# Recommendation tower with a CIN: pairs of fields shared anew between VectorE and GpSimd, and one more bank per tile on ScalarE in tiles 2 to 7

### What does this kernel compute?

```python
def _cin_layer(x0, xk, W, b):
    return relu(einsum('bhd,bmd,shm->bsd', xk, x0, W) + b[None, :, None])

e  = stack([tbl_f[ids[:, f]] for f in range(39)], axis=1)   # 2048 x 39 x 16, float32
x1 = _cin_layer(e, e, W1, b1)                               # 2048 x 128 x 16
x2 = _cin_layer(e, x1, W2, b2)                              # 2048 x 128 x 16
z  = concatenate([x1.sum(-1), x2.sum(-1)], axis=-1)         # sums over d
h  = relu(concatenate([z, dense_ctx], 1) @ W_top1 + b_top1) # 272 -> 512
h  = relu(h @ W_top2 + b_top2)                              # 512 -> 256
y  = h @ W_top3                                             # 256 -> 1
```

### What does the change do?

For chunks 2 to 4 VectorE makes pair groups 0 to 4 and GpSimd groups 5 and 6, issued after the second gather of the chunk before; for chunk 5 VectorE makes groups 0 to 2 and GpSimd the rest. Tiles 2 to 7 have three chained and seven wide banks in place of four and six, in a period of 12 places. The sum over d of an even tile is issued one tile later, beside that of the odd one. The turning of x0 for chunk 0 (TensorE) and its copy (ScalarE) come after the first layer's contraction and relu.

```diff
@@ -54,6 +54,17 @@
 FIRST = 5
+def by_vector(q):
+    return list(range(KT if q < 2 else 5 if q < FIRST else 3 if q == FIRST else 0))
+def by_pool(q):
+    return [e for e in range(KT) if e not in by_vector(q)]
 BANK = 4
@@ -61,8 +72,10 @@
 NB = len(FIELD0) - 1
 CHAIN = [0, 1, 2, 3]
 WIDE = [4, 5, 6, 7, 8, 9]
-NF = sum(FIELD0[n + 1] - FIELD0[n] for n in CHAIN)
-NW = len(WIDE)
+EARLY = range(2, 8)
+EARLY_CHAIN = [0, 1, 2]
+EARLY_WIDE = [3, 4, 5, 6, 7, 8, 9]
 LAST_CHAIN = [0, 1, 2, 3, 4, 5]
 LAST_WIDE = [6, 7, 8, 9]
@@ -76,24 +89,35 @@
 PERIOD = "WCWWCWCWCW"
+EARLY_PERIOD = "WCWWCWWCWWCW"
 LAST_PERIOD = [4, 6, 7, 5, 8, 9]
 def chain_of(t):
-    return CHAIN if t < NT - 1 else LAST_CHAIN
+    return EARLY_CHAIN if t in EARLY else CHAIN if t < NT - 1 else LAST_CHAIN
 def wide_of(t):
-    return WIDE if t < NT - 1 else LAST_WIDE
+    return EARLY_WIDE if t in EARLY else WIDE if t < NT - 1 else LAST_WIDE
+def fields_of(t, n):
+    return sum(FIELD0[i + 1] - FIELD0[i] for i in chain_of(t) if i < n)
+FIELDS0 = [sum(fields_of(i, NB) for i in range(t)) for t in range(NT + 1)]
+WIDES0 = [sum(len(wide_of(i)) for i in range(t)) for t in range(NT + 1)]
 SLOTS = []
 SLOT0 = []
 for p in range(NT):
     SLOT0.append(len(SLOTS))
-    chain = [(p, n) for n in CHAIN]
-    wide = [(p - 1, n) for n in WIDE] if p > 0 else []
-    for kind in PERIOD:
+    chain = [(p, n) for n in chain_of(p) if n in CHAIN]
+    wide = [(p - 1, n) for n in wide_of(p - 1)] if p > 0 else []
+    for kind in EARLY_PERIOD if p in EARLY or p - 1 in EARLY else PERIOD:
         of = chain if kind == "C" else wide
         if of:
             SLOTS.append(of.pop(0))
@@ -141,7 +165,8 @@
 FIRST_ORDER, FIRST_AT = [0, 1, 2, 3, 4, 5, 6], [6, 10, 14, 18, 22, 26, 30]
 SPLIT_ORDER, SPLIT_AT = [0, 2, 1, 3, 4, 5, 6], [9, 11, 14, 17, 24, 27, 30]
 HIGH_AT = [9, 17]
-PAIRS_IN = [[0, 1, 2], [3, 4], [5, 6], []]
+VECTOR_AT = [0, 3, 6]
+PAIRS_IN = [[3, 4], [5], [6], []]
 HEAD = 3
@@ -183,10 +208,14 @@
         return first + (after - first) * k // STEPS
     if q + 1 < FIRST:
-        for e in range(KT):
+        for e in by_pool(q + 1):
+            plan("pool_multiply_between", TILE0[q], (q + 1, e))
+        for e in by_vector(q + 1):
             plan("multiply", NEXT_MULTIPLY_AT[e] if q == 0 else at((MULTIPLY_AT if q == 1 else AHEAD_MULTIPLY_AT)[e]), (q + 1, e))
     else:
         ahead, lists = (0, PAIRS_IN) if q + 1 == FIRST else (1, SPREAD_PAIRS_IN)
+        for e in by_vector(q + 1):
+            plan("multiply", at(VECTOR_AT[e]), (q + 1, e))
         for i, some in enumerate(lists):
             for e in some:
                 plan("pool_multiply", TILE0[q] + i - ahead, (q + 1, e))
@@ -207,7 +236,8 @@
 for t in range(NT):
     plan("relu_x2", min(SLOT0[min(t + 3, NT + 1)], NS), t)
-    plan("sum_x2", min(SLOT0[min(t + 3, NT + 1)] + 4, NS), t)
+    plan("sum_x2", min(SLOT0[min(t + 3 + (1 - t % 2 if t < KNOWN_TILES - 1 else 0), NT + 1)] + 4, NS), t)
 for m, at in enumerate(LAYER1_AT):
     plan("layer1_z1", at, m)
@@ -366,29 +396,35 @@
         def chunks_of_rows(n):
             return sum(r < n for r in ROW0)
-        def wait_pairs(eng, q, n):
-            if q < FIRST:
-                eng.wait_ge(first_pair_set, q * KT + n)
+        def wait_pair(eng, q, e):
+            if e in by_vector(q):
+                eng.wait_ge(first_pair_set, sum(len(by_vector(i)) for i in range(q)) + by_vector(q).index(e) + 1)
             else:
-                eng.wait_ge(pair_set, (q - FIRST) * KT + n)
+                eng.wait_ge(pair_set, sum(len(by_pool(i)) for i in range(q)) + by_pool(q).index(e) + 1)
+        def wait_all_pairs(eng, q):
+            if by_vector(q):
+                wait_pair(eng, q, by_vector(q)[-1])
+            if by_pool(q):
+                wait_pair(eng, q, by_pool(q)[-1])
...
@@ -464,13 +500,17 @@
                     if p < PACED:
                         pool.wait_ge(bank_full, SLOT0[p] + (i if p == 0 else 2 * i) + 1)
                     gather(c, c + 1)
+                    if i == 1:
+                        for q, e in due("pool_multiply_between", p):
+                            multiply(q, e)
             def multiply(q, e):
                 u, n = q % 2, cols(q)
                 f, g = EDGES[e]
-                if e == 0:
-                    pool.wait_ge(fac_in[u][f], 16 * loads(q))
+                if e == by_pool(q)[0]:
+                    for i in range(g):
+                        pool.wait_ge(fac_in[u][i], 16 * loads(q))
                     pool.wait_ge(x1_sum, q)
                 pool.wait_ge(fac_in[u][g], 16 * loads(q))
                 pool.tensor_tensor(pair[:, e, 0:n], fac[:, u, g, 0:n], fac[:, u, f, 0:n],
...
@@ -590,10 +630,10 @@
                 high_w2(i)
             for g in range(KEPT):
                 keep_tile(g)
-            keep_x0(0)
             high_w2(EARLY_PIECES)
             act.wait_ge(b1_in, 16)
             relu_x1(0)
+            keep_x0(0)
             for i in range(EARLY_PIECES + 1, PIECES):
                 high_w2(i)
@@ -607,7 +647,7 @@
                     for h, e in enumerate(HALVES):
                         act.copy(w1h[:, h, :], w1c[:, e, :]).then_inc(w1_high, 1)
                 if n in wide_of(t):
-                    if n == WIDE[0] and t == TILE0[CHUNK_OF[t]]:
+                    if n == wide_of(t)[0] and t == TILE0[CHUNK_OF[t]]:
                         act.wait_ge(x0_set, CHUNK_OF[t] + 1)
                     act.wait_ge(bank_full, s + 1)
                     for b in range(LANES):
...
@@ -937,10 +977,10 @@
                     mm = pe.matmul(ps[0:KR, g, j * each:(j + 1) * each], pick[:, g, j, :], emb[:, 0:each], start=True,
                                    stop=True)
                 mm.then_inc(picked, 1)
-            turn_x0(0)
             pe.wait_ge(w1_sum, 1)
             for e in order_of(0):
                 contract(0, e)
+            turn_x0(0)
             turns = 1
             for s in range(NS):
                 t, n = SLOTS[s]
```

More of the change, by code:

```diff
@@ L367, in chunks_of_rows @@
             return sum(r < n for r in ROW0)
-        def wait_pairs(eng, q, n):
-            if q < FIRST:
-                eng.wait_ge(first_pair_set, q * KT + n)
-            else:
-                eng.wait_ge(pair_set, (q - FIRST) * KT + n)
+        def wait_pair(eng, q, e):
+            if e in by_vector(q):
+                eng.wait_ge(first_pair_set, sum(len(by_vector(i)) for i in range(q)) + by_vector(q).index(e) + 1)
+            else:
+                eng.wait_ge(pair_set, sum(len(by_pool(i)) for i in range(q)) + by_pool(q).index(e) + 1)
[4 more added lines that the diff above has]
+                wait_pair(eng, q, by_pool(q)[-1])
         def chain_step(t, n, b):
-            return t * NF + FIELD0[n] - FIELD0[CHAIN[0]] + b
+            return FIELDS0[t] + fields_of(t, n) + b
         def wide_step(t, n):
-            return t * NW + wide_of(t).index(n)
+            return WIDES0[t] + wide_of(t).index(n)
         def wides_before(t, n):
@@ L386, in wides_before @@
             some = sum(i in wide_of(t) for i in order[:order.index(n)])
-            return t * NW + some if some else 0
+            return WIDES0[t] + some if some else 0
         def chains_before(t, n):
             order = [SLOTS[s][1] for s in ADD_ORDER if SLOTS[s][0] == t]
-            return t * NF + sum(FIELD0[i + 1] - FIELD0[i] for i in order[:order.index(n)] if i in chain_of(t))
+            return FIELDS0[t] + sum(FIELD0[i + 1] - FIELD0[i] for i in order[:order.index(n)] if i in chain_of(t))
         def shifted(q, g):
@@ L434, in _ @@
                 if q >= 2:
-                    wait_pairs(sp, q - 2, KT)
+                    wait_all_pairs(sp, q - 2)
                 wait(sp, x0_turned, q - 1)
@@ L487, in sum_lanes @@
                 own = lanes[:, t % SETS, :, :]
-                pool.wait_ge(added, (t + 1) * NW)
+                pool.wait_ge(added, WIDES0[t + 1])
                 pool.tensor_tensor(own[:, 0:2, :], own[:, 0:2, :], own[:, 2:4, :], ALU.add).then_inc(halved, 1)
@@ L528, in high_pair @@
                 n = cols(q)
-                wait_pairs(act, q, e + 1)
+                wait_pair(act, q, e)
                 act.copy(pair_high[:, HALVES.index(e), 0:n], pair[:, e, 0:n]).then_inc(pair_high_set, 1)
@@ L579, in load_groups @@
                 if q >= 2:
-                    wait_pairs(act, q - 2, KT)
+                    wait_all_pairs(act, q - 2)
                 for g in SHARED_GROUPS:
@@ L728, in add_wide @@
                 dve.wait_ge(scaled, (wide_step(t, n) + 1) * LANES)
-                if n == WIDE[0] or t == NT - 1:
+                if n == wide_of(t)[0] or t == NT - 1:
                     dve.wait_ge(chained, chains_before(t, n))
-                if n != WIDE[0]:
+                if n != wide_of(t)[0]:
                     dve.wait_ge(added, wide_step(t, n))
@@ L781, in _ @@
             own = lanes[:, (NT - 1) % SETS, :, :]
-            dve.wait_ge(added, (NT - 1) * NW + len(LAST_WIDE))
```

(3 more changed lines are left out.)

### What did one profiled run look like?

One profiled execution on the slowest core, in us unless ns is written; L12 is line 12 of the kernel. 1 busy time (PEld: TensorE's weight loads), 2 busy tenths in 40 slices (PEclk: granted clock), 3 DMA queues, 4 the chain that ended last, 5 costly groups with the idle time before them and its releaser, 6 DMA issues.

```text
span 325.4 us, 5089 instructions; the slowest of 8 cores (321.4 to 325.4 us)
## 1 busy us (share of the span) xinstructions
PE 310.5 (95%) x1358; PEld 232.5 (71%) x1358; DVE 284.5 (87%) x756; ACT 239.4 (74%) x848; POOL 189.6 (58%) x204
## 2 busy tenths in 40 slices
PE   8968979998998999899999999999999999999997
PEld 3546657786666677677777778687777776788786
DVE  3449989999998988899889898999999988999992
ACT  1236467877667877797888787978797889888971
POOL 6836765567654988978858895878273531111110
PEclk9999999999999999999999999999999999999999
DMA  6453123115018302300150015000500000000000
GB/s 161 109 179 88 28 72 78 22 26 162 5 31 235 100 5 67 116 3 5 27 156 3 7 23 159 3 7 6 164 13 0 2 2 0 0 1 3 0 0 2
DMA packets 14588, 16.82 MB, mean 52 GB/s; under 512 B 4342, under 2 KB 9557, under 8 KB 14559
## 3 DMA queue, kind: packets, MB, share of 16 engines
q1 hardware_dynamic: 11159, 15.32, 16.1%
q0 software_dynamic: 2880, 0.69, 2.7%
q10 hardware_dynamic: 520, 0.48, 0.6%
HBM read 15.21 MB, written 1.26 MB: 51 GB/s over the span
## 4 chain that ended last, share of the span: by engine, by line
PE 71%; DVE 19%; issue 5%; ACT 3%; POOL 0%; DVEq 0%; another core or an unknown queue 0%; POOLq 0%; ACTq 0%
PE ps L911 18%; PE ps L918 16%; PE ps L912 16%; PE ps L843 10%; DVE lanes L721 9%; DVE lanes L733 7%; PE ps L924 4%; ACT ps L616 2%; PE ps L878 1%; DVE pair L646 1%; PE ps L855 1%; PE ps L869 1%; PE ps L838 1%; PE ps L825 1%; PE ps L840 1%
## 5 line engine op out<-in xcount | busy, mean ns | idle before, releaser
L616 ACT ACTIVATE ps<-ps,x 128x128 f32<-128x128 f32 x760 | 209.1, 364 | 56.6 <-PE ps L918 46.5
L911 PE MATMUL ps<-w2h,x1h 128*128 128x512 f32 (+1 forms) x320 | 146.0, 456 | 5.7 <-DVE lanes L733 3.2
L733 DVE TENSOR_TENSOR lanes<-ps,lanes 128x512 f32<-128x512 f32 x190 | 130.3, 686 | 12.6 <-ACT ps L616 7.9
L918 PE MATMUL ps<-w2h,x1l 128*128 128x512 f32 (+1 forms) x320 | 123.7, 388 | 0.8 <-DVE x1l L670 0.4
L912 PE MATMUL ps<-w2l,x1h 128*128 128x512 f32 (+1 forms) x320 | 123.6, 386 | 0.0
L458 POOL DMA_INDIRECT emb<-table,rows x90 | 94.0, 1045 | 32.5 <-issue 20.8
L721 DVE SCALAR_TENSOR_TENSOR lanes<-ps,x,lanes 128x128 f32<-128x128 f32 x360 | 101.5, 345 | 3.6 <-PE ps L918 2.6
L911 PEld LDWEIGHTS ps<-w2h,x1h 128*128 128x128 f32 x320 | 60.2, 188 | 32.0 <-DVE lanes L733 10.7
L912 PEld LDWEIGHTS ps<-w2l,x1h 128*128 128x128 f32 x320 | 60.4, 189 | 15.3 <-issue 7.7
L489 POOL TENSOR_TENSOR lanes<-lanes 128x256 f32<-128x256 f32 x31 | 23.3, 750 | 81.8 <-DVE lanes L733 81.4
L918 PEld LDWEIGHTS ps<-w2h,x1l 128*128 128x128 f32 x320 | 60.0, 188 | 13.9 <-DVE x1l L670 0.8
(11 more groups left out here) (58 smaller groups left out, 134.2 us busy)
## 6 DMA issues: line engine op xcount, KB each, us to landing
fac<-fields SPq DMA_DIRECT2D x30, 234.0 KB
w2f<-w SPq DMA_DIRECT2D x4, 512.0 KB
emb<-table,rows POOLq DMA_INDIRECT x90
fac<-fields SPq DMA_DIRECT2D x11, 117.0 KB
fields<-emb SPq DMA_DIRECT2D x18, 53.6 KB
wt1s<-wt SPq DMA_DIRECT2D x1, 768.0 KB, 6.7
wt2s<-wt SPq DMA_DIRECT2D x1, 512.0 KB, 6.9
fac<-fields ACTq DMA_DIRECT2D x4, 117.0 KB
```

The source lines that it names most:

```text
L616: act.activation(lane, lane, ACT.Copy, scale=x0[:, t, m:m + 1]).then_inc(scaled, 1)
L733: dve.tensor_tensor(own, bank(s), own, ALU.add).then_inc(added, 1)
L911: pe.matmul(dst, part_of_x1(x1h, t), w2h[:, w], start=True, stop=False)
L918: pe.matmul(dst, part_of_x1(x1l, t), w2h[:, w], start=False, stop=True).then_inc(bank_full, 1)
```

### How long did it take before?

| | before |
|---|---|
| time, median of 3 runs | 327.71 us (326.11 to 329.55) |
| profiled execution: its own time | 327.23 us |
| its span (slowest core) | 325.4 us (cores 321.4 to 325.4) |
| TensorE busy | 310.5 us, 95% |
| VectorE busy | 284.5 us, 87% |
| ScalarE busy | 239.4 us, 74% |
| GpSimd busy | 189.6 us, 58% |
| granted TensorE clock | full throughout |
| chain that ended last | TensorE 71%, VectorE 19%, issue 5%, ScalarE 3% |

### Did it help?

The edit cost 1.5% of the run time.

The changed kernel took 333.69 us (median of 4 runs, 331.50 to 333.85), against 328.62 us before (4 runs). The ratio is 1.0151 with a 95% interval of 1.0076 to 1.0226: about 5 us slower, where 4 us faster was predicted. Ratios here leave out executions in a slower state that every kernel falls into at times. The profiled execution took 331.50 us, with spans of 326.3 to 329.6 us on its cores, where before they were 321.4 to 325.4 us.

The account below looks back on a forecast made before the run. VectorE was taken as the busier engine to relieve in tiles 2 to 7, TensorE as full from 137 us. Gains of 3, 0.5 (chunk 4) and 0.5 us (sums, x0) took 4 us off 327.7, giving 323.7 us, range 320.5 to 327.5.

Parts of the forecast that it names:

- VectorE loses 6.2 us in tiles 2 to 7: Tiles 2 to 7: wide additions for chained banks save VectorE 3.1 us, pairs moved to GpSimd another 3.1 us.
- TensorE idles there and 3 us of that can be won: Tiles 2 to 7: TensorE's own work fills 56 of 61 us, so at most 5 us, counted as 3.
- GpSimd's multiplies fit in its free time: Tiles 2 to 7: GpSimd, with 22 us free, takes two pairs each of chunks 2 to 4 without delay.
- the route that the prediction named for the slower side: GpSimd's multiplies delay gathers and lane sums, TensorE stalls some 6 us, giving 330 us; slower by over 1%: chance 0.06.
- The seventh bank is free for ScalarE: Tiles 2 to 7: ScalarE's added lanes, about 1.1 us a tile, fit in its 18 us of free time.
- Chunk 4 wins 0.5 us: Chunk 4, 102 to 137 us: of TensorE's 2.1 us idle, 0.5 may go as GpSimd loses 3 multiplies.
- The sums side by side and x0's turning are worth 0.5 us: Paired sums over d and the later turning of x0 together save 0.5 us.
- The range: Whole kernel: 320.5 to 327.5 us around 323.7 us; chance of faster by over 1% 0.57, within 1% 0.37.

### Why was the prediction wrong?

**Main cause.** The changed kernel is 5 us slower (1.0151) mainly because the slack is gone that had hidden the place of one VectorE instruction. VectorE runs its instructions in order, and in both kernels the first multiply of chunk 4's pairs stands ahead of chunk 3's x1l (the low part of x1), which TensorE needs. That multiply waits for chunk 4's fields, which come by a gather, a store to memory and a load. On core 0 before the change, VectorE was so busy that it got there 2.8 us after chunk 3's x1, when the fields had all but landed: it waited 0.15 us and TensorE 0.5 us. In the changed kernel it got there 1.6 us after x1, the fields landed 3.5 us after it, VectorE waited 1.95 us and TensorE 2.57 us. With this multiply (and chunk 3's first) moved just behind x1l, and all else as changed, TensorE waited under 0.1 us for x1l on all 8 cores, the stretch from x1 of chunk 3 to x1 of chunk 4 fell from 25.3 to 21.9 us, and the ratio from 1.0151 to 1.0039 (1.0004 to 1.0074). By the middle values that is three quarters of the loss (six tenths by the medians of all runs, slower ones too); the two intervals all but touch.

The queue rule agrees with the Trainium skill, PSUM — Partial Sum Buffer, section Engine vs sequencer instructions: it has ScalarE's, VectorE's and GpSimd's queues as strict FIFO.

**The clock nearly doubled the price.** After such stalls the granted clock fell from 2.4 to 1.2 GHz for some 3.5 us on 7 of 8 cores (two such pieces on one of them); before it fell on none. With GpSimd's gathers issued ahead of its multiplies, the same stretch took 21.7 to 22.7 us on cores that kept the clock and 24.4 to 24.9 us on those that lost it, and the ratio was still 1.0119. Over the runs in the ratios, 3 of 32 cores had the full clock throughout in the changed kernel, 36 of 56 with the two multiplies behind x1l, and 111 of 136 before the change on that chip. The fall isn't certain: with six wide banks in every tile, one core kept full clock with TensorE busy for 1.85 of 5 us. The Trainium skill, TensorE: Matmul & The Clock Gate, section HAM oscillation — how this bites in real kernels, prices time at the lower clock at half of itself, which would be an estimate of about 1.7 us for 3.5 us. The cores above differ by a little more (about 2.3 us), and those that lost the clock include longer waits.

**Point by point.**

- *VectorE loses 6.2 us in tiles 2 to 7.* Right in kind and about in size: its busy time in 41 to 102 us fell from 57.99 to 51.01 us, though that still holds 1.7 us in which one of its multiplies stood behind two of GpSimd's.
- *TensorE idles there and 3 us of that can be won.* This is the step that failed. It took VectorE's work as what TensorE waited for, and summed work, not order and arrival. The freed time became a wait for a DMA at two places. TensorE ran 224 matmuls in that stretch instead of 245. Nor were 3 us to be had without the stall: with the two multiplies behind x1l, the stretches from x1 of chunk 2 to that of chunk 4 were only 0.5 us shorter than before the change (17.98 for 18.20 and 21.93 for 22.26 us). The waits of TensorE before the change show why (core 0, 34 to 95 us: waiter, what it waited for, us in total, times, longest). Only the first of the three kinds is for a bank that VectorE adds up; the others go by when pairs and x1l come:

```profile
PE ps L911 <- DVE lanes L733: 1.3, 2, 0.8
PE ps L843 <- DVE pair L646: 1.0, 1, 1.0
PE ps L918 <- DVE x1l L670: 1.0, 2, 0.5
```

- *GpSimd's multiplies fit in its free time.* Its time did suffice, but two of them stood between gathers; the last gather of chunk 4 ended 4.4 us ahead of chunk 3's x1 instead of 5.0. With six wide banks kept in every tile and all else as changed, it was 3.4 us ahead, and the stretch still took 25.4 us. This is the route that the prediction named for the slower side, and it put the price at 6 us. But it isn't the cause by itself: with the pairs of chunks 2 to 4 back on VectorE the stretch took 25.5 us and the ratio was 1.0123. On core 0, of the 1.8 us by which VectorE's wait grew, 1.3 us is VectorE coming sooner and 0.5 us the fields coming later, both against x1; with the pairs back, VectorE still came 1.1 us sooner than before the change and the fields 1.0 us later. With GpSimd's gathers issued first the fields came no later than before the change (at most 2.7 us after x1), VectorE came 1.1 to 1.8 us after x1, and TensorE still waited 0.5 to 1.8 us: VectorE's sooner coming is enough for a part of the wait. The step also left out that the two engines hold each other up: where GpSimd's two multiplies for chunk 4 overlapped one of VectorE's, that one took 2.4 us instead of 0.7 us. It cost TensorE no wait that shows.
- *The seventh bank is free for ScalarE.* Its load was never the limit: it was busy for 44.8 of 61 us in 41 to 102 us. But the new period takes a slot out of tile 2, so chunk 2's first contraction comes one slot sooner relative to its fields, and on core 0 TensorE waited 1.94 us for that pair instead of 1.05 us. The stretch from x1 of chunk 1 to x1 of chunk 2 went from 18.7 to 19.8 us, and back to 18.7 us with six wide banks. Over the profiles of the five kernels with seven banks in tile 2, the clock fell at 34 to 60 us on 18 of 40 cores; over the three with six, on 0 of 24.
- *Chunk 4 wins 0.5 us.* It won nothing: from x1 of chunk 4 to x1 of chunk 6 it was 68.67 us before and 68.96 us after.
- *The sums side by side and x0's turning are worth 0.5 us.* Wrong sign for the sums: each late chunk took 0.17 us longer, and 34.59 us again with single sums alone put back. A pair of sums costs 0.45 us of TensorE, two single ones 0.22 us each. The place costs: a sum used to stand ahead of each late chunk's first contraction, and without it TensorE waits 0.12 us there. x0's turning wasn't tested by itself, but chunk 1's x1 came at 36.29 us after the change and at 36.31 us before (medians of 8 cores), so it won nothing that shows.
- *The range.* The gain had a sum from rows, the loss only a guess of 6 us. The order of VectorE's instructions at the seam, which the trace of before shows with its wait of 0.15 us for the fields, wasn't read.

With the two multiplies behind x1l, a rest of 0.4% stays. By the stretches, the first contraction of chunk 2 (0.9 us), the late chunks (0.5 us) and 4 to 6 (0.3 us) cost it, less 0.5 us won at 2 to 4; this is read from one profile each. What stays open: whether x0's later turning makes a core fall behind early (in the profiles of five of the six other kernels one or two cores lost clock before 34 us, in that of before and of the changed kernel none); and why the store of the fields took 1.3 us longer in the kernel with the pairs back.

### What carries over to other kernels?

Before taking work off an engine that looks like the limit, find what its next instruction with a DMA operand waits for, and what stands behind it in that engine's order: slack that hides a landing isn't visible as a wait until the engine is faster. Put the instruction that another engine needs at once (here x1l) ahead of one that depends on a transfer; it cost one number here and brought back 1.1%. Then count a fall of TensorE's clock to the price of such a stall (here it came after waits of 2.0 us and more on 7 of 8 cores, and not after one of 1.8 us on the eighth), and look at all cores, since the slowest sets the time.

### What did the runs show of the hardware that wasn't expected?

- A stall of TensorE of about 2 to 3 us was often followed by some 3.5 us at 1.2 GHz, with passes of 0.43 us instead of 0.23 us; at the same two places before the change (chunk 2's first contraction and chunk 3's x1l) TensorE stalled for 1.6 us at most on any core, and no core's clock fell. The length of one wait doesn't settle it: with GpSimd's gathers issued ahead of its multiplies, waits of 1.24 and 0.49 us close together were followed by a fall on one core.
- A multiply of VectorE that overlapped two multiplies of GpSimd, all with both inputs from `fac`, took 2.43 us instead of 0.69 us and ended after them, on every core. With the pairs of chunks 2 to 4 back on VectorE, or with GpSimd's multiplies issued after its gathers, no such multiply took over 1.1 us on any core.
- Two short fp32 sums (two matmuls of 8 columns each) back to back cost TensorE as much as two apart, 0.22 us each beyond the passes around them.
- GpSimd's multiply of 512 columns takes 1.29 us and VectorE's 0.69 us. The Trainium skill, Trainium Architecture — The Big Picture, section The five engines, in one table, has GpSimd twice as slow as VectorE in streaming elementwise work; the trace agrees, with a factor of 1.9.
